# Wide reciprocals on VectorE, and a new order of five pieces around the last graph's copies

### What does this kernel compute?

```python
h = jnp.maximum(_layernorm(x, axis=-1), 0.0)
x = x + _L0_gnn_ref(h, adj, adj, ...)   # attention
h = jnp.maximum(_layernorm(x, axis=-1), 0.0)
x = x + _L1_gnn_ref(h, adj, ...)        # convolution, messages, gates
...
# attention
scores = jnp.einsum('bhid,bhjd->bhij', q, k) / math.sqrt(HD) + edge_bias
scores = jnp.where(adj_mask[:, None], scores, -jnp.inf)
attn = jax.nn.softmax(scores, axis=-1)
out = jnp.einsum('bhij,bhjd->bhid', attn, v)
return out.transpose(0, 2, 1, 3).reshape(b, n, D) @ W_o.T
...
# second layer
x_conv = relu(bn(conv17(relu(bn(conv1(x))))) + x)
A = jnp.exp(-dist) * mask
x_nmp = jnp.einsum('bnm,bmd->bnd', A, relu(x @ w_msg.T + b_msg))
r, z = sigmoid(gi_r + gh_r), sigmoid(gi_z + gh_z)
nn_ = jnp.tanh(gi_n + r * gh_n)         # gh_n: the state product of the candidate
return (1.0 - z) * nn_ + z * x
```

### Which lines change?

The ScalarE copy that spreads the reciprocals from 8 to 128 columns is taken out; VectorE's reciprocal reads the sums with a repeated index and writes the 128 columns itself, for each graph. On ScalarE the copy n_hi goes behind the copies of the last graph's transposed probabilities and of the spread reciprocals. On TensorE the candidate's state product (ps_ghn) goes behind the last graph's transposes and the spread. On VectorE n_lo goes behind moments_1, and the row maximum of the next group's first graph ahead of the odd columns of y. On GpSimd the root of the first layer norm goes behind all four edges and behind the root of the second.

```diff
--- before.py
+++ after.py
@@ -118,7 +118,6 @@
         minus_max = sb("minus_max", [P, G, H])
         sums = sb("sums", [P, G, H])
         probT = sb("probT", [P, 2, H, P])
-        rden = sb("rden", [P, G, H])
         aT = sb("aT", [P, G * P])
         rden_wide = sb("rden_wide", [P, G * H, HD])
         xr = sb("xr", [P, G, P])
@@ -214,7 +213,6 @@
         qk_full = [sem(f"{n}_full") for n in ("q", "k")]
         odd_full, even_full = sem("odd_full"), sem("even_full")
         spread_full, spread_made = sem("spread_full"), sem("spread_made")
-        rden_widened = sem("rden_widened")
 
         (h2_made, hT_made, h1_made, u_made, msg_made, near_made, v_made, exp_made,
          probT_made, n_hi_made, c_hi_made, ghn_made, aT_made, r_tanh_made, z_tanh_made,
@@ -450,7 +448,7 @@
                     for b in range(G):
                         count(gp, probT_full, t * (2 * G) + (2 * b + 2) if has(t) else 0)
                         edge(t + 1, b, 1 - q)
-                        if b == (1 if isinstance(t, int) and t == -1 else 2) and has(t + 2):
+                        if b == 1 and isinstance(t, int) and t == -1:
                             rstd(mv1, ve1, rstd1, moments1, var1_made, rstd1_made, t + 2)
                         if b == 2 and isinstance(t, int) and t == -1:
 
@@ -460,10 +458,10 @@
                             gp.wait_ge(iv_sum, 1)
                             gp.tensor_tensor(iv[:, :], iv[:, :], minus_half[:, 0:2], ALU.pow
                                              ).then_inc(iv_ready, 1)
-                elif has(t + 2):
-                    rstd(mv1, ve1, rstd1, moments1, var1_made, rstd1_made, t + 2)
                 if has(t):
                     rstd(mv2, ve2, rstd2, moments2, var2_made, rstd2_made, t)
+                if has(t + 2) and not (isinstance(t, int) and t == -1):
+                    rstd(mv1, ve1, rstd1, moments1, var1_made, rstd1_made, t + 2)
                 if has(l):
                     groups(gp, ghn_made, l)
                     groups(gp, r_made, l)
@@ -615,21 +613,15 @@
                 copy_probT(1)
                 exp(t, 3)
                 copy_probT(2)
-                if has(l):
-                    groups(act, nmp_full, l)
-                    groups(act, gin_full, l - 1)
-                    nc.scalar.activation(n_hi[:, :], ps_nmp, ACT.Copy).then_inc(n_hi_made, 1)
-                if has(t):
-                    groups(act, rden_made, t, G)
-                    groups(act, spread_full, t - 1)
-                    nc.scalar.activation(rden_wide[:, :, :],
-                                         rden[:, :, :].rearrange("p b h -> p (b h)").unsqueeze(2)
-                                         .broadcast_to([P, G * H, HD]), ACT.Copy).then_inc(rden_widened, 1)
                 copy_probT(3)
                 if has(t):
                     groups(act, spread_full, t)
                     groups(act, wo_full, t - 1)
                     nc.scalar.activation(aT[:, :], ps_spread, ACT.Copy).then_inc(spread_made, 1)
+                if has(l):
+                    groups(act, nmp_full, l)
+                    groups(act, gin_full, l - 1)
+                    nc.scalar.activation(n_hi[:, :], ps_nmp, ACT.Copy).then_inc(n_hi_made, 1)
                 if has(l):
                     groups(act, ghn_full, l)
                     groups(act, rg_made, l - 1)
@@ -777,7 +769,9 @@
 
                     if has(g):
                         count(dve, exp_made, g * G + (b + 1))
-                        V_.reciprocal(rden[:, b], sums[:, b]).then_inc(rden_made, 1)
+                        groups(dve, spread_full, g - 1)
+                        V_.reciprocal(rden_wide[:, b * H:(b + 1) * H, :],
+                                      sums[:, b].unsqueeze(2).broadcast_to([P, H, HD])).then_inc(rden_made, 1)
 
                 if has(l):
                     groups(dve, h2_made, l)
@@ -840,13 +834,13 @@
                     V_.tensor_tensor(out_t[:, q].rearrange("p b n -> p (b n)"), ps_outT,
                                      x2[:, q].rearrange("p b n -> p (b n)"), ALU.add).then_inc(out_made, 1)
                 even_columns()
+                if has(t + 2):
+                    moments_1(t + 2, q)
                 if has(l):
                     groups(dve, n_hi_made, l)
                     groups(dve, gin_full, l - 1)
                     V_.tensor_tensor(n_lo[:, :], ps_nmp, n_hi[:, :].bitcast(F32), ALU.subtract
                                      ).then_inc(n_lo_made, 1)
-                if has(t + 2):
-                    moments_1(t + 2, q)
                 if isinstance(t, int) and t == -1:
                     setup(2, FIRST_PAIRS)
                     V_.tensor_tensor(c2_n[:, :, 2:TAPS:2], c2_n[:, :, 1:TAPS - 1:2], c2_n[:, :, 2:TAPS:2],
@@ -858,14 +852,14 @@
                     groups(dve, av_full, t, G)
                     groups(dve, spread_made, t)
                     V_.tensor_tensor(aT[:, :], ps_av, aT[:, :], ALU.mult).then_inc(aT_made, 1)
+                if not opening:
+                    row_max(p, 0)
                 if has(l):
 
                     groups(dve, conv2_full, l)
                     groups(dve, odd_res_made, l)
                     V_.scalar_tensor_tensor(y_halves[:, :, :, 1], ps_pairs, scale12[:, 1:2], odd_res[:, :, :],
                                             ALU.mult, ALU.add).then_inc(y_made, 1)
-                if not opening:
-                    row_max(p, 0)
                 if has(t):
                     groups(dve, wo_full, t)
                     dve.wait_ge(xr_in, t * 16 + 16)
@@ -1165,19 +1159,19 @@
                         last = mm(ps_nmp[:, b * P:(b + 1) * P], msg[:, b], AT[:, b], start=True, stop=True)
                     last.then_inc(nmp_full, 1)
                 pair_taps(0, 3)
-                if has(l):
-                    groups(pe, edge_added, t, G)
-                    groups(pe, ghn_made, l - 1)
-                    three(ps_ghn, W_HN, h2T, True, True).then_inc(ghn_full, 1)
                 flip(3)
                 if has(t):
-                    groups(pe, rden_widened, t)
+                    groups(pe, rden_made, t, G)
                     groups(pe, out_made, t - 2)
                     for b in range(G):
                         last = nc.tensor.transpose(
                             ps_spread[:, b * P:(b + 1) * P],
                             rden_wide[:, b * H:(b + 1) * H, :].rearrange("p h d -> p (h d)"), ident[:, :])
                     last.then_inc(spread_full, 1)
+                if has(l):
+                    groups(pe, edge_added, t, G)
+                    groups(pe, ghn_made, l - 1)
+                    three(ps_ghn, W_HN, h2T, True, True).then_inc(ghn_full, 1)
                 pair_taps(3, 6)
                 if isinstance(t, int) and t == -1:
                     setup(2, 4)
```

### What does the profiler show before the change?

How to read it: one execution, slowest core, us unless ns; L and a number is a source line. 1 busy time by engine, 2 the same in 40 slices (tenths; PEclk the granted TensorE clock), 3 DMA queues, 4 the chain that set the end, 5 groups by cost and what they waited for, 6 DMA issues and landing times. The chain is left out here.

```text
span 629.2 us, 14939 instructions
## 1 busy us (share of the span) xinstructions
PE 573.1 (91%) x4922; PEld 511.0 (81%) x4922; DVE 455.2 (72%) x964; ACT 478.6 (76%) x1550; POOL 474.1 (75%) x342
## 2 busy tenths in 40 slices
PE   3666799999999999999999999999999999999893
PEld 2555688889898888888898988888888988879792
DVE  3583577787887878787878878777878878775532
ACT  2384696969797897969697878969696978869431
POOL 6948196978979696978889796969789796952233
PEclk9766799999999999999999999999999999999997
DMA  6928191826445281917354362918263443700000
GB/s 204 219 75 176 39 199 35 201 59 177 89 135 116 101 167 33 227 41 181 70 163 94 126 135 74 194 33 209 58 170 82 146 88 107 146 18 19 2 18 17
DMA packets 51532, 69.85 MB, mean 111 GB/s; under 512 B 4537, under 2 KB 38992, under 8 KB 47280
## 3 DMA queue, kind: packets, MB, share of 16 engines
q1 hardware_dynamic: 51504, 69.50, 45.8%
HBM read 48.32 MB, written 20.97 MB: 110 GB/s over the span
## 5 line engine op out<-in xcount | busy, mean ns | idle before, releaser
L533 ACT ACTIVATE prob<-prob,minus_max 128x128 f32<-128x128 f32 x512 | 198.2, 396 | 11.0 <-DVE minus_max L773 11.0
L412 POOL TENSOR_TENSOR prob<-prob,neg 128x1024 f32<-128x1024 f32 x64 | 157.9, 2467 | 5.0
L408 POOL TENSOR_TENSOR prob<-adj_t,we 128x1024 f32<-128x1024 f32 x64 | 124.0, 1938 | 15.0 <-PE ps_t L1076 10.3
L533 ACT ACTIVATION_READ_ACCUMULATOR prob<-prob,minus_max 128x1 f32 x512 | 100.0, 195 | 0.0
L773 DVE TENSOR_REDUCE minus_max<-prob 128x8 f32<-128x1024 f32 x64 | 77.8, 1215 | 1.2
L1076 PE MATMUL ps_t<-ident,prob 128*128 128x128 f32 x512 | 70.9, 283 | 0.6 <-ACT probT L544 0.6
L544 ACT ACTIVATE probT<-ps_t 128x512 f32<-128x512 f32 x128 | 69.0, 594 | 0.5 <-PE ps_t L1076 0.5
L731 DVE TENSOR_TENSOR prob<-ps_s,prob 128x1024 f32<-128x1024 f32 x48 | 57.8, 1204 | 13.4 <-PE ps_s L987 13.2
L471 POOL TENSOR_TENSOR late<-ghn,late 128x512 f32<-128x512 f32 x16 | 25.6, 1599 | 53.9 <-issue 51.3
L1076 PEld LDWEIGHTS ps_t<-ident,prob 128*128 128x128 f32 x512 | 59.1, 145 | 7.9 <-issue 3.6
L1088 PE MATMUL ps_s<-probT,v_pad 128*32 128x128 f32 x1024 | 40.5, 285 | 15.4 <-ACT probT L544 15.4
(11 more groups left out here) (201 smaller groups left out, 1737.5 us busy)
## 6 DMA issues: line engine op xcount, KB each, us to landing
Q<-qk_dram SPq DMA_DIRECT2D x64, 256.0 KB, 4.6
qk_dram<-q_split SPq DMA_DIRECT2D x16, 512.0 KB, 2.8
qk_dram<-k_split SPq DMA_DIRECT2D x16, 512.0 KB, 3.5
K<-qk_dram SPq DMA_DIRECT2D x32, 256.0 KB, 7.5
K<-qk_dram SPq DMA_DIRECT2D x64, 128.0 KB, 8.1
xt<-in_x_dram SPq DMA_DIRECT2D x16, 256.0 KB, 4.2
adj_t<-in_adj_dram SPq DMA_DIRECT2D x16, 256.0 KB, 2.8
xr<-in_x_dram SPq DMA_DIRECT2D x16, 256.0 KB, 2.8
```

The source lines that it names most:

```text
L408: gp.tensor_tensor(prob[:, b], adj_t[:, parity, b].unsqueeze(1).broadcast_to([P, H, P]), we[:, :].unsqueeze(2).broadcast_to([P, H, P]), AL ...
L412: gp.tensor_tensor(prob[:, b], prob[:, b], neg[:, b].unsqueeze(1).broadcast_to([P, H, P]), ALU.add).then_inc(edge_made, 1)
L533: last = nc.scalar.activation(prob[:, b, h], prob[:, b, h], ACT.Exp, bias=minus_max[:, b, h:h + 1], accum_out=sums[:, b, h:h + 1])
```

### What were the times without the change?

| what | value |
|---|---|
| median of 3 runs | 630.09 us (629.97 to 632.24) |
| profiled execution, its own time | 631.01 us |
| its span in the profile | 629.2 us |
| TensorE matmuls busy | 573.1 us (91%) |
| ScalarE busy | 478.6 us (76%) |
| GpSimd busy | 474.1 us (75%) |
| VectorE busy | 455.2 us (72%) |
| rden to rden_wide on ScalarE (L625), 16 times | 0.64 us each |
| ScalarE idle before c_hi (L640) at 304.6 to 307.9 us | 3.29 us |
| VectorE waiting for rstd2 at 311.4 to 312.7 us | 1.20 us |

### What was predicted before the run?

TensorE was taken to bound the loop at about 34.9 us a group. Added reciprocal work makes the output projection wait 0.3 us over 14 groups, 4 us slower: 634 us, range 626.5 to 642.

### Faster or slower?

Slower: a run takes 0.71% more time than it did.

The changed kernel took 634.28 us as the median of 7 runs (632.71 to 639.76), the kernel before 630.04 us beside it (629.54 to 632.24). The ratio is 1.0071 with a 95% interval of 1.0042 to 1.0100: slower by 0.7%. The profiled execution of the changed kernel was its longest, 639.76 us. Beside the profile before (631.01 us) 5.5 us of the difference lie ahead of the loop's middle: the first output projection starts at 61.1 us in place of 57.0 us, and the next one 42.3 us later in place of 40.9 us, at a mean granted clock of TensorE of 0.83 in place of 0.87 between the two. So this profile is read for the loop, where one step is like the other, and not for its whole span.

A forecast was written before the change was run, and what follows sets the result against it.

The forecast's parts named there:

- TensorE bounds the loop and waits only ahead of the second weighing matmuls: TensorE in the loop: its only idle time is 0.79 us, behind a ScalarE chain whose members the change doesn't touch.
- the ScalarE copy taken out is worth nothing: ScalarE: loses a copy of 0.64 us a group, worth nothing, as it later stands idle 3.29 us before c_hi.
- a wide reciprocal costs about 1.0 us: VectorE's four reciprocals a group: about 1.0 us each held likelier than 0.3 us, some 3 us more work a group.
- this work makes the product aT of attention and reciprocals 0.3 to 0.4 us late: Attention's end: aT ends 0.3 to 0.4 us later, the output projection waits 0.3 us over 14 groups, 4 us slower.
- the row maximum in the hole ahead of the odd columns: VectorE: the row maximum, put into the 0.52 us hole ahead of the odd columns, wins x2 back its delay.
- the second root costs VectorE about 0.1 us: Layer norm roots: the second root costs VectorE about 0.1 us.
- The strongest way to the other side: Reciprocals cost 0.3 us, x2 0.35 us earlier, gate chain 0.15 to 0.2 us: 627 us; faster by over 0.5%: 0.15.

The follow-up runs named there:

- the order alone: The changed kernel with the narrow reciprocals and the ScalarE copy put back, the five moves kept: 630.87 us, ratio 1.0013.

### Why was the prediction right in the total and wrong in its path?

The total was right: 634.0 us was forecast, 634.28 us measured, slower by 0.7%. The path to it was not, and so the agreement of the totals is luck: the 4 us that were put to one cause came from two others, less what the moves won. The main cause of the loss is a collision of VectorE and GpSimd which the prediction didn't name. The third of three operations with which VectorE finishes the gates grew from 0.42 us to 1.50 us in 12 of the 13 middle steps of the loop, because GpSimd's product of the reset gate and the candidate's state product ran beside it. With only that product started 0.37 us later, the changed kernel took 628.66 us in place of 634.28 us, and a step 34.77 us in place of 35.12 us. The 13 middle steps hold 3.1 us of the 4.2 us that the change cost; where the rest lies was not settled.

Point by point:

- That TensorE bounds the loop and waits only ahead of the second weighing matmuls, for a chain on ScalarE that starts at the gates' last matmul, and that the change touches no member of this chain: right for the kernel before, and wrong in the last part. The diff edits no member, but one of them, the candidate's tanh, waits for a VectorE sum that stands behind the stretched operation. From the gates' first tanh to the candidate's tanh the chain is 4.39 us, before 4.30 us, and with the product held back 4.03 us. The wait ahead of the weighing went from 0.79 to 0.68 us, and TensorE has a new one of 0.43 us.
- That the ScalarE copy taken out is worth nothing, since ScalarE later stands idle: right as far as the runs tell. Its wait ahead of its copy c_hi grew from 3.29 to 4.05 us.
- That a wide reciprocal costs about 1.0 us: right, 0.947 us. From 8 to 128 elements it grows by (947-198)/120 = 6.2 ns an element, where VectorE's other operations grow by about 1 ns. VectorE's busy time grew by 47.7 us over the kernel.
- That this work makes the product aT of attention and reciprocals 0.3 to 0.4 us late and the output projection wait for it, 4 us in all: wrong, and this is the step that failed. With the wide reciprocals alone the kernel took 629.82 us, beside 630.06 us for the kernel before, and the slack of 0.78 us ahead of the edge add stayed as it was. In the changed kernel the projection follows the matmul in front of it with no gap. Even by the rows before the term was too large: aT ended at 306.83 us and the projection started at 307.15 us, so that 0.32 us of the delay were free. And the sum had taken the durations of the other VectorE operations as fixed. The two that follow the last two reciprocals became shorter: in the middle steps the even columns of the convolution's result fell from 1.72 to 0.97 us and the adjacency weights AT from 1.32 to 0.94 us, which is 1.13 us of the 1.5 us that these reciprocals add. Both lie beside a GpSimd product of the edges and end at a fixed distance behind it, 0.28 and 0.55 us, whenever they start; so a reciprocal ahead of them took time that would have been waited out. In the middle steps of the run with the moves but narrow reciprocals they still took 1.71 and 1.32 us. No run took the GpSimd products away.
- That the row maximum in the hole ahead of the odd columns wins the residual sum x2 back its delay: right in kind and too small. There was no delay to win back, so x2 starts 0.53 us earlier behind aT (2.19 us in place of 2.72 us).
- That the second root costs VectorE about 0.1 us: right, a gap of 0.14 us between the two groups of normalisations (the second starts 1.26 us behind the first, and four of them take 1.12 us).
- The strongest way to the other side, that x2 and with it the gate chain come earlier and the kernel gains: this is what the moves do when nothing stands in the way, though it was tied to reciprocals of 0.3 us and these took 0.95 us. With the product held back and the candidate's state product put back to its old place, a step took 34.64 us, 0.24 us less than before, all of it between the gates' first tanh and the candidate's (4.04 us in place of 4.30 us). The kernel took 624.45 us, ratio 0.9906; the 13 middle steps hold 3.1 us of that gain.
- The later place of the candidate's state product was not priced. Counted from the candidate's tanh, the last graph's transposes then start 0.7 us earlier, while ScalarE is still emptying their banks: they take 1.13 us in place of 1.03 us. Moving it alone, with the collision gone, changes a step from 34.64 to 34.77 us. With the state product alone put back and the GpSimd product left free, the collision was gone from the middle steps too, the step was 34.63 us and the kernel took 628.77 us. So putting back that one move takes both costs away; why its place bears on the collision was not found.

The step is the sum of these differences: 34.88 us before, 0.24 us won by the other moves, 0.13 us lost by the state product's place and 0.34 us by the collision, which gives 35.11 us, where 35.12 us was measured. The three parts are differences of neighbouring runs, so that they add up by themselves and are no further proof.

The Trainium skill, page "SBUF — State Buffer", section "Who interferes with whom", says that VectorE and GpSimd share one pair of SBUF ports under an exclusive lock held for the whole instruction, and that tensor_scalar can take that pair. The trace agrees: where the product is served first, the third operation, a tensor_scalar of 0.42 us, ends 0.28 us behind it, and where the third operation is served first, the product takes 1.68 us in place of 1.28 us.

How the collision comes to cost a step 0.34 us is seen in order: h_lo, the low half of the second layer's normalised input for the next group, stands behind the third operation in VectorE's list and starts 2.10 us behind the first in place of 1.26 us. TensorE waits 0.43 us for it, and the sum for the candidate's tanh stands behind it, though the product that this sum needs is done 0.8 us earlier. VectorE had the work of 0.42 us only, but it lies right ahead of the chain that sets the step.

### What carries over to other kernels?

Before a sum of durations is trusted, look at which VectorE and GpSimd operations on SBUF lie side by side, for their times are not constants: here the same instruction took 0.42 or 1.50 us, and a reordering moved such pairs both ways. Where two of them can meet ahead of the critical chain, fix their order with a wait: the product 0.37 us later made the kernel 5.6 us faster. And test a change of several parts in its parts: here the wide reciprocals were free, the moves won 0.24 us a step, and one move and a collision ate that and as much again. A total that comes out as forecast is no proof of the path to it.

### What did the runs show of the hardware that was not expected?

Which of the two engines wins isn't told by when the product starts. Counted from the start of the first gate operation the product starts at 0.552 to 0.567 us in 12 steps of the kernel before, where VectorE wins, and at 0.549 to 0.556 us in 12 steps of the changed one, where GpSimd wins. With the wide reciprocals alone it starts at 0.548 to 0.557 us in 12 steps, and VectorE wins. With the order alone, it starts at 0.550 us in the second step, where the third operation is 1.50 us, and at 0.554 us in the third step, where it is 0.42 us. All these starts lie within the second gate operation. In the last three steps of each of the five kernels in which the product isn't held back, it starts 0.02 us ahead of the second gate operation, with the first one over; there the product always wins, and the second operation takes 1.52 to 1.54 us. The page "SBUF — State Buffer" of the Trainium skill, section "Who interferes with whom", says that issue order decides who blocks. In the last three steps the trace agrees; in the middle steps the product starts 0.11 us ahead of the third operation in both outcomes, so that the order by start times doesn't tell the winner. What does was not found.

The outcome tends to stay as it is from step to step: in the changed kernel it held for 12 steps in a row, with the order alone it held for two and then was gone for the rest of the loop. Why it stays, and why it went, was not tested.
